# Sparse experts with tokens stationary, all shared blocks ahead of the routed ones

**Trace summary.** The page is one execution under the profiler, slowest core; times in us unless marked ns, Lnnn a source line. Parts: engine busy times, 40 slices in busy tenths (PEclk is TensorE's granted clock), DMA queues, the critical chain, the costliest instruction groups (busy, mean ns, idle before and its releaser), DMA issues. The chain is left out here.

```text
span 1785.2 us, 38568 instructions
## 1 busy us (share of the span) xinstructions
PE 1303.1 (73%) x14556; PEld 953.3 (53%) x14556; DVE 965.2 (54%) x2426; ACT 822.5 (46%) x1631; POOL 639.0 (36%) x554
## 2 busy tenths in 40 slices
PE   1599999999999999998226269999116666642993
PEld 1367667776677776676215257777113444431551
DVE  4466565656566655555366322222456777774336
ACT  5665555656555555554154212223154555535331
POOL 1353444444444423333134711111323444443501
PEclk9899999999999999999658679999555666655997
DMA  2200000000000000000313511110310000000101
GB/s 88 71 10 14 13 10 9 14 14 13 13 13 10 9 5 4 4 2 5 100 43 110 193 58 54 50 53 25 94 53 1 0 0 0 0 0 21 36 0 47
DMA packets 38049, 56.23 MB, mean 31 GB/s; under 512 B 7533, under 2 KB 30447, under 8 KB 37520
## 3 DMA queue, kind: packets, MB, share of 16 engines
q1 hardware_dynamic: 34064, 44.54, 8.2%
q0 software_dynamic: 3840, 9.66, 1.5%
HBM read 40.33 MB, written 14.76 MB: 31 GB/s over the span
## 5 line engine op out<-in xcount | busy, mean ns | idle before, releaser
L1330 PE MATMUL a_pj<-xt,a_w 128*128 128x512 f16 x768 | 190.6, 386 | 23.4 <-DMA a_beta<-betas 12.9
L1594 ACT ACTIVATE a_ms<-a_mem 128x516 f32<-128x516 f32 x112 | 67.4, 601 | 271.8 <-PE a_mem L1482 271.8
L1330 PEld LDWEIGHTS a_pj<-xt,a_w 128*128 128x128 f16 x768 | 65.8, 99 | 106.0 <-issue 27.6
L1709 DVE RECIPROCAL a_rdk<-a_numk 128x2 f32<-128x2 f32 x112 | 19.0, 170 | 190.7 <-PE a_numk L1467 190.1
L1300 POOL TENSOR_TENSOR a_sm<-a_sm,a_red 128x512 f32<-128x512 f32 x32 | 33.4, 1042 | 207.8 <-DVE a_red L1664 207.8
L973 DVE TENSOR_TENSOR f_hv<-f_vp,f_sil 128x384 f32<-128x384 f32 x55 | 30.6, 557 | 137.2 <-ACT f_sil L914 137.2
L1645 DVE SCALAR_TENSOR_TENSOR a_sg<-a_x,a_ee 128x512 f32<-128x512 f32 x128 | 100.1, 782 | 7.6 <-ACT a_ee L1560 7.2
L914 ACT ACTIVATE f_sil<-f_up 128x384 f32<-128x384 f32 x55 | 26.8, 488 | 161.6 <-PE f_vp L822 161.6
L808 POOL DMA_INDIRECT y_by_choice<-f_yb,f_xg x39 | 38.4, 984 | 175.2 <-ACT f_yb L931 175.2
L1295 POOL TENSOR_TENSOR a_vs<-a_v,a_vs 128x512 f16<-128x512 f32 x64 | 73.6, 1160 | 74.6 <-ACT a_v L1566 74.4
L2006 POOL TENSOR_TENSOR a_sds<-a_sd,a_sds 128x512 f16<-128x512 f32 x51 | 66.1, 1325 | 89.5 <-ACT a_sds L1978 89.5
(11 more groups left out here) (270 smaller groups left out, 3616.1 us busy)
## 6 DMA issues: line engine op xcount, KB each, us to landing
f_wst<-w_ffn SPq DMA_DIRECT2D x33, 384.0 KB, 4.7
f_xg<-x_by_expert SPq DMA_DIRECT2D x39, 130.0 KB, 2.1
a_wst<-w_attn SPq DMA_DIRECT2D x24, 192.0 KB, 2.4
f_zb<-y_by_choice SPq DMA_DIRECT2D x8, 512.0 KB, 4.3
x_first<-x_turned SPq DMA_DIRECT2D x4, 512.0 KB, 5.7
a_at<-wo_attn SPq DMA_DIRECT2D x1, 2048.0 KB, 12.3
y_attn<-a_yst SPq DMA_DIRECT2D x128, 16.0 KB, 1.5
y<-y_attn SPq DMA_DIRECT2D x4, 512.0 KB, 6.8
```

Of the source, the lines that this page charges most:

```text
L1330: last = pe.matmul(out, wa(i), xa(j), start=start and n == 0, stop=stop and n == 2, skip_group_check=True)
L1594: act.activation(ms[:, :, :, 0:DH + 1], mem[:, :, :, 0:DH + 1], ACT.Copy).then_inc(m["ms_r"], 1)
```

**Old kernel.**

| what | before |
|---|---|
| median of three runs | 1786.81 us |
| profiled execution, its span | 1787.03 us, 1785.2 us |
| TensorE busy in the span | 1303.1 us (73%) |
| VectorE, ScalarE, GpSimd busy | 965.2, 822.5, 639.0 us |
| 940 to 1000 us, shared blocks: TensorE busy, of 20 us each | 12.71, 13.93, 11.56 us, at granted clock 0.76, 0.93, 0.76 |
| 1000 to 1040 us: TensorE busy | 1.13 and 1.23 us, at clock 0.50 |
| 1060 to 1240 us, routed blocks: TensorE busy, of 20 us each | 18.6 to 18.8 us, at clock 1.00 |
| 980 to 1000 us, the busiest stretch of DMA | 286 GB/s |
| 1260 to 1300 us: TensorE busy | 0 us |

**Task.**

```python
E, K = (8, 2)
H = DIM * 4 // 3                      # 341
shared = jax.nn.silu(x @ sw1.T) * (x @ sw3.T) @ sw2.T
probs = jax.nn.softmax(x @ wr.T, axis=-1)
top_p, top_i = jax.lax.top_k(probs, K)
top_p = top_p / jnp.sum(top_p, axis=-1, keepdims=True)
gates = jnp.sum(jax.nn.one_hot(top_i, E, dtype=x.dtype) * top_p[..., None], axis=-2)
u = jnp.einsum('bsd,ehd->bseh', x, ew1)
v = jnp.einsum('bsd,ehd->bseh', x, ew3)
h = jax.nn.silu(u) * v
eo = jnp.einsum('bseh,edh->bsed', h, ew2)
return shared + jnp.einsum('bsed,bse->bsd', eo, gates)
```

**Patch.** All sixteen shared blocks stand ahead of the first routed block. For the up and the gate product the tokens are now stationary and the weights move, 341 columns at a time; the hidden block is turned afterwards by three transposes in 32 bits, in a pipeline of three blocks instead of two. The weights are packed anew for it, and GpSimd splits tiles 2, 3, 4 and 6 instead of 2, 5, 8, 11 and 14. Blank rows are no longer scattered: the whole table of rows is filled with blanks from DRAM by nine transfers, issued by ScalarE during the first attention. The second scatter goes in two halves, and the loads of the final sum all have buffers of their own, in memory that the phase no longer uses.

```diff
-FIRST = 12
-
-
-def moe_phase(nc, name, w_dram, xt, xrow, y, ident, wr_dram, upper_dram, ztab_dram, tab_dram, xs_dram, z_dram):
-
-    WC = 2 * KC * P + D
+FIRST = TILES
+PIECES = ((0, 2 * HID0), (2 * HID0, 2 * HID0), (4 * HID0, HT * D))
+FAR = 1 << 20
+FILLS = [(r * REGION // P, min((r + 1) * REGION // P, (E0 * REGION + P) // P)) for r in range(E0 + 1)]
...
-    POOL_TILES = (2, 5, 8, 11, 14)
+    POOL_TILES = (2, 3, 4, 6)
...
-        tx = [ph.ps(f"tx{i}", [P, 512]) for i in range(2)]
-        rp = tx[0]
+        ht = ph.ps("ht", [P, 512])
+        rp = ph.ps("tx", [P, 512])
+        tx = rp[:].bitcast(F16)
...
+        def chosen(r, b):
+            if r:
+                return wst[:].rearrange("p q c -> p (q c)")[:, b * TPB * D:(b + 1) * TPB * D].rearrange(
+                    "p (t d) -> p t d", d=D)
+            return xrow[:, b * TPB:(b + 1) * TPB, 0:D].bitcast(F32)
...
-                sp.wait_ge(m["scat0"], 16 * TILES)
-                sp.wait_ge(m["scatz"], 16 * (E0 + 1))
-                sp.wait_ge(m["scat1"], 16 * TILES)
+                for i in range(4):
+                    sp.wait_ge(m[f"scat{i}"], 8 * TILES)
...
+                sp.wait_ge(m["w_lov"], NQ - len(POOL_TILES))
+                sp.wait_ge(m["w_lop"], len(POOL_TILES))
                 for b in range(B):
                     for r in range(2):
-                        if b:
-                            sp.wait_ge(m[f"z_add{r}"], b)
-                        sp.dma_start(zb[:, r], src[:, r, b]).then_inc(m[f"z_in{r}"], 16)
+                        sp.dma_start(chosen(r, b), src[:, r, b]).then_inc(z_in[r][b], 16)
...
-                pool.wait_ge(m["c_set"], 4)
+                pool.wait_ge(blank_in, 16 * len(FILLS))
                 pool.wait_ge(m["r_idx0"], 1)
                 for t in range(TILES):
                     pool.indirect_dma_start(xs_dram, bass.IndirectOffsetOnAxis(idx[:, 0, t:t + 1], 0), xrow[:, t],
-                                            None).then_inc(m["scat0"], 16)
-                pool.wait_ge(m["r_zero"], 1)
-                for e in range(E0 + 1):
-                    pool.indirect_dma_start(xs_dram, bass.IndirectOffsetOnAxis(zidx[:, e:e + 1], 0), zsrc[:],
-                                            None).then_inc(m["scatz"], 16)
+                                            None).then_inc(m[f"scat{t // 8}"], 16)
                 pool.wait_ge(m["r_idx1"], 1)
-                pool.wait_ge(m["r_meta1"], 1)
-                for t in range(TILES):
-                    pool.indirect_dma_start(xs_dram, bass.IndirectOffsetOnAxis(idx[:, 1, t:t + 1], 0), xrow[:, t],
-                                            None).then_inc(m["scat1"], 16)
+                for half in range(2):
+                    some = slice(half * 8, half * 8 + 8)
+                    pool.wait_ge(m[f"scat{half}"], 8 * TILES)
+                    pool.tensor_copy(xrow[:, some, D:D + 1], ztab[:, 1, some].unsqueeze(2)).then_inc(m["r_meta1"], 1)
+                    pool.tensor_copy(xrow[:, some, D + 1:D + 2].bitcast(F32),
+                                     gates[:, 1, some].unsqueeze(2)).then_inc(m["r_meta1"], 1)
+                    pool.wait_ge(m["r_meta1"], half * 2 + 2)
+                    for t in range(half * 8, half * 8 + 8):
+                        pool.indirect_dma_start(xs_dram, bass.IndirectOffsetOnAxis(idx[:, 1, t:t + 1], 0), xrow[:, t],
+                                                None).then_inc(m[f"scat{2 + half}"], 16)
...
-                    for dst, col in ((up, 0), (vp, KC * P)):
-                        for h in range(HT):
-                            for kc in range(KC):
-                                last = three(dst[i % 2][:, h * P:(h + 1) * P], lambda p: wcol(p, h, col + kc * P, P),
-                                             lambda p: xt[:, p, kc, e * P:(e + 1) * P] if kind == "s" else
-                                             xb[:, e % 3, p * KC + kc],
-                                             h == 0 and kc == 0, h == HT - 1 and kc == KC - 1)
+                    for dst, col in ((up, 0), (vp, HID0)):
+                        for kc in range(KC):
+                            for n, (p, q) in enumerate(((0, 0), (1, 0), (0, 1))):
+                                last = pe.matmul(dst[i % 2][:, 0:HID0],
+                                                 xt[:, p, kc, e * P:(e + 1) * P] if kind == "s" else
+                                                 xb[:, e % 3, p * KC + kc],
+                                                 wcol(q, kc * 2 * HID0 + col, HID0), start=kc == 0 and n == 0,
+                                                 stop=kc == KC - 1 and n == 2, skip_group_check=True)
                     last.then_inc(m["uv_full"], 1)
 
+                def flip(i):
+                    pe.wait_ge(m["h_ready"], i + 1)
+                    if i:
+                        pe.wait_ge(m["hl_r"], i)
+                    for h in range(HT):
+                        last = pe.transpose(ht[:, h * P:(h + 1) * P], hv[:, i % 2, h * P:(h + 1) * P], ident32[:])
+                    last.then_inc(m["t_full"], 1)
...
-                                     lambda p: wcol(p, h, 2 * KC * P, D), h == 0, h == HT - 1)
+                                     lambda p: wcol(p, 4 * HID0 + h * D, D), h == 0, h == HT - 1)
...
+                    if 0 <= i + 2 < NB:
+                        if i + 2 == FIRST:
+                            pe.wait_ge(m["r_blocks"], 1)
+                        held[i + 2] = weights(i + 2)
+                        products(i + 2, held[i + 2])
                     if 0 <= i + 1 < NB:
-                        if i + 1 == FIRST:
-                            pe.wait_ge(m["r_blocks"], 1)
-                        held[i + 1] = weights(i + 1)
-                        products(i + 1, held[i + 1])
+                        flip(i + 1)
                     if 0 <= i:
                         down(i, held.pop(i))
...
-                    act.activation(hh[:, i % 2], hv[:, i % 2], ACT.Copy).then_inc(m["hh_r"], 1)
+                    act.activation(hh[:, i % 2], ht[:, 0:HT * P], ACT.Copy).then_inc(m["hh_r"], 1)
...
+                    v.tensor_tensor(hl[:, i % 2], ht[:, 0:HT * P], hh[:, i % 2], ALU.subtract).then_inc(m["hl_r"], 1)
...
-                def spare():
-                    own(v.tensor_copy(cnt[:, 0:E0], rp[:, 2 * P:2 * P + E0]))
-                    own(v.tensor_tensor(zf[:], cnt[:], tab[:, zbase], ALU.add))
-                    v.tensor_copy(zidx[:], zf[:]).then_inc(m["r_zero"], 1)
...
-                        hidden(i + 1)
                         hidden_lo(i + 1)
-                        if i + 1 in ROUTE:
-                            ROUTE[i + 1]()
-                        for _ in range(LO_EACH[i + 1] if i + 1 < len(LO_EACH) else 0):
-                            weight_lo(todo.pop(0))
+                    if i + 2 in ROUTE:
+                        ROUTE[i + 2]()
+                    for _ in range(LO_EACH[i + 2] if 0 <= i + 2 < len(LO_EACH) else 0):
+                        weight_lo(todo.pop(0))
...
-RANK_AT = 2
-META_AT = 8
-LO_EACH = (1, 1, 1, 1, 1, 2, 3, 4, 2, 2, 1, 1)
+RANK_AT = 1
+LO_EACH = (0, 0, 0, 0, 1, 2, 2, 2, 2, 2, 2, 2, 2, 2, 2)
...
+                to, blank, filled = fill
                 act.wait_ge(m["w0_lo"], 3)
                 act.wait_ge(m["wo_lo"], 4)
+                for a, e in FILLS:
+                    act.dma_start(to[a * P:e * P, :].rearrange("(n p) w -> n p w", p=P),
+                                  blank.unsqueeze(0).to_broadcast([e - a, P, ROW])).then_inc(filled, 16)
```

More of the change, by code:

```diff
@@ L657, with moe_phase @@
 HT = -(-HID0 // P)
-FIRST = 12
-def moe_phase(nc, name, w_dram, xt, xrow, y, ident, wr_dram, upper_dram, ztab_dram, tab_dram, xs_dram, z_dram):
-    WC = 2 * KC * P + D
+FIRST = TILES
+PIECES = ((0, 2 * HID0), (2 * HID0, 2 * HID0), (4 * HID0, HT * D))
+FAR = 1 << 20
+FILLS = [(r * REGION // P, min((r + 1) * REGION // P, (E0 * REGION + P) // P)) for r in range(E0 + 1)]
+def moe_phase(nc, name, w_dram, xt, xrow, y, ident, wr_dram, upper_dram, ztab_dram, tab_dram, xs_dram, z_dram, eye_dram,
+              blank_in):
+    WC = HT * D
+    WT = sum(n for _, n in PIECES)
     NW, NX = 6, 8
@@ L676, in moe_phase @@
         wsc = ph.sb("wsc", [P, 1])
-        w = ph.sb("w", [P, E0 + 1, 2, HT, WC], F16)
-        sil = ph.sb("sil", [P, 2, HT * P])
+        w = ph.sb("w", [P, E0 + 1, 2, WT], F16)
+        sil = ph.sb("sil", [P, 2, HID0])
         hv = ph.sb("hv", [P, 2, HT * P])
@@ L684, in moe_phase @@
         yb = ph.sb("yb", [P, 3, D])
-        zb = ph.sb("zb", [P, 2, TPB, D])
+        ident32 = ph.sb("ident32", [P, P])
         wr32 = ph.sb("wr32", [P, KC, E0])
@@ L704, in moe_phase @@
         idx = ph.sb("idx", [P, 2, TILES], U32)
-        cnt = ph.sb("cnt", [P, E0 + 1])
-        zidx = ph.sb("zidx", [P, E0 + 1], U32)
-        zf = ph.sb("zf", [P, E0 + 1])
+        gates = ph.sb("gates", [P, 2, TILES])
+        cnt = ph.sb("cnt", [P, E0])
         more = ph.sb("more", [P, E0, TILES])
```

(136 more changed lines are left out.)

29 lines of the change are left out of this document (9 added, 20 removed).

**Forecast.** It took TensorE to bound the routed blocks, GpSimd's scatters the stretch before and single-buffer reloads the tail; savings of 35 + 22 + 9 = 66 us, against a few for the fill, gave 1721 us, 8 in 10 between 1697 and 1748.

**Effect.** The kernel now needs 23.9% more time.

The changed kernel took 2214.66 us, the median of four runs (2210.97 to 2215.47), against 1786.66 us before: 1.239 times as long, with a 95% interval of 1.2366 to 1.2415. It became 428 us slower. The profiled execution has a span of 2213.2 us against 1785.2 us.

The account below looks back on a forecast made before the run.

Parts of the forecast that it names:

- a few microseconds in the sum: First attention: filling the 18 MB row table beside it may cost a few microseconds, set against the 66 us saved.
- the rival: Attention: the fill holds up weight loads and ScalarE for its whole 128 us, ending near 1849 us; slower, chance 0.04.
- A routed block 4.0 us instead of 4.9, 35 us in all: Expert layer, TensorE: 341-column matmuls plus three transposes save 0.91 us a block, 35 us over 39 routed blocks.
- The routed blocks start 22 us earlier, near 1020: Before the first routed block: GpSimd starts scattering some 10 us earlier and drops nine blank scatters, 12 us.
- The tail 30 to 21 us: After the last routed scatter: with all loads of the four sums in flight, 30 us shrink to about 21.
- the sum of the terms: Whole kernel: 35 us from routed blocks, 22 from their earlier start and 9 from the tail, 66 us saved.

**Why the prediction was wrong.**

The main cause of the outcome is the fill of the row table, in the form in which it is written. Each of its first eight transfers copies one blank block 17 times, and such a transfer ran on a single DMA engine, at 27 GB/s. ScalarE issues them in front of its part of attention. From the third one on, an issue lasted about until the fill two places ahead had drained (six of the nine issues took 78.6 to 87.2 us): ScalarE did nothing else for 520.1 us, and TensorE waited for it. With 16 copies per transfer instead of 17, and nothing else changed, the kernel took 1696.19 us instead of 2214.66. The fill added to the kernel before, alone, made it 532 us slower in its one run.

- **The fill: a few microseconds in the sum, 128 us in the rival.** This is the step that failed. The sum put the fill of the row table at a few microseconds beside attention, and gave no reason: I took the 18 MB for something that runs at the rate that other transfers reach, and never asked over how many engines this transfer is spread. The rival, a slower kernel because the fill holds up ScalarE and attention's loads for its whole length, had the mechanism that came true, but sized it with the 286 GB/s of the kernel's busiest stretch. It also counted each byte twice, for reading and for writing, where the profile's rate counts it once. At the 27 GB/s measured, the 18.24 MB took 672 us. ScalarE was free after 520.1 us because it is held only until the last fills are issued; the rest ran on beside attention.
- **Who is held, and by what.** A slow transfer need not hold its issuer. With the slow fills issued one behind every second unit of attention, each issue took 0.6 to 1.3 us and the kernel 1741.43 us. In the changed kernel, too, the first two fills were issued in 2.0 us together; the third issue ended at 147.0 us, and the first fill's last write came at 147.1 us. So ScalarE was held when it issued a fill with two others still queued on the same engine; one ahead did not hold it.
- **A second cost that the prediction did not separate.** In that spaced form the fill still cost 55 us against the same form with 16 copies (1741.43 against 1686.02 us), because attention's weight loads, one share of which meets the fill on the busy engine, took 13.9 us to land instead of 2.4: fifteen of a load's sixteen completions were there after 2.4 us in the median. In the changed kernel itself little of it shows: 532.9 us were lost ahead of the expert layer, 520.1 of them in ScalarE's wait.
- **A routed block 4.0 us instead of 4.9, 35 us in all.** Right in mechanism, too small. With the fill out of the way (16 copies per fill, one behind every second unit, 1686.02 us) GpSimd's first and last output scatters lie 121.2 us apart (186.7 before), 65.5 us less, and a block takes 3.28 us. I charged each new instruction its group's busy time per instruction, in which the end of a group, running beside the start of the next one, is counted in both. The starts on the timeline give the true steps: six 341-column matmuls pass in 0.87 us (145 ns each, not 162) and three transposes in 0.33 us (110 ns each, not 160). Besides, the first up product came 0.62 to 0.79 us behind the start of the input's transposes in the routed blocks before, and comes 0.22 us behind it now; I had left that gap of 0.4 us in.
- **The routed blocks start 22 us earlier, near 1020.** Right in cause, a little small. In that same kernel the row scatters ended at 1011.6 us instead of 1034.0, 22.4 us earlier, and TensorE stood idle for 8.0 us until the first routed rows were loaded: the scatter chain set the start, as argued. The first routed product began at 1021.2 us instead of 1049.5, so 28.4 us earlier. The other 6 us are the work between the arrival of the rows and that product: the up and gate products of one shared block, where before there were those of two and a gap of 2.1 us.
- **The tail 30 to 21 us.** Right: from the last output scatter at 1153.5 us to the end of VectorE's last sum at 1174.1 us it took 20.7 us, against 30.4 us before.

Without the fill the sum of the terms was 66 us, and the chip gave 101 us (1686.02 against 1787.31). The forecast of the expert layer was a third too low; one transfer in another phase, put at a few microseconds without asking on how many engines it runs, turned the sign.

**What to carry to other kernels.**

Price a transfer by its bytes and by the number of DMA engines that it runs on, and read that number from the trace: a DMA share that stood at one sixteenth (0.06) while a single transfer was under way was here the sign that one engine did all the work. A count of 17 or of 16 in the outermost place of an access pattern made 27 or 331 GB/s of the same copy. An engine that computes should not be given several slow transfers in a row to issue: here it was held from the third one on until those ahead had drained. Spaced between its own pieces of work, each cost it about a microsecond to issue, though attention's loads still queued behind them.

**What the runs showed of the hardware that was not expected.**

- A transfer of 17 blocks from DRAM to DRAM ran on one DMA engine: pieces of 33,280 bytes at 1.232 us each, 27 GB/s, with the DMA share at 0.06. Transfers of 16 blocks reached 331 GB/s together, with the share at 0.98.
- Issuing a fill from ScalarE took 0.6 to 1.4 us when the queue ahead was short or held one slow fill of 68 pieces, and 78.6 to 87.2 us when two such fills lay ahead on the same engine (13.7 us for the last, a single copy). With 16 copies nine fills in a row, at most 36 pieces per engine, went through without such a wait. Worked out from the ends of the issues, the ends of the fills and 1.23 us a piece, some 135 to 140 pieces lay on the engine whenever a held issue ended; that is an estimate, and whether pieces are what counts was not tried.
- A single busy DMA engine lengthened the landing of loads of 192 KB from 2.4 to 13.9 us in the median; fifteen of a load's sixteen completions still came after 2.4 us. On the busy engine pieces of the two transfers took turns, 1,536 bytes of the load and then 33,280 bytes of the fill; whether smaller pieces of the fill would hold the load up less was not tried.
- In the routed blocks, without a gap, TensorE issued 341-column matmuls every 145 ns and 32-bit transposes of 128 columns every 110 ns at the granted clock of 1.00; busy time per instruction gave 172 ns (40.3 us for 234) and 163 ns (0.49 us for three), since neighbouring groups overlap.
